# GpSimd's program reordered: key stacks between the first layer's weight splits, the last layer's first splits after the second batch's queries

## The diff under test

The split function takes a second function that it calls within its rounds. The key stack is cut in three: `key_parts` (the subtraction for the router's bias, the high and low parts of the keys) after round 2 of the first layer, `stack_keys(0)` after round 3 and `stack_keys(1)` after round 4, each between the down split of that round and the up split of the next. In the last layer the low parts of the second batch's queries and a fill of zeros, which stood between rounds 1 and 2, go ahead of round 0; the gate's rests stay ahead of round 2. The first layer's loop on GpSimd is unrolled.

```diff
-            def split(s, up, down, between=None):
+            def split(s, up, down, beside):
                 def body(j):
                     for i in range(s.body):
                         slot = i % 2
                         r = j * s.body + i
-                        if s is s1 and known(j) and i == 2:
-                            between()
+                        if s is s1 and known(j):
+                            beside(r)
                         pool.wait_ge(s.loaded[slot], j * (8 * s.body) + (i // 2) * 16 + 16)
                         wait(pool, s.up_read, (r - 1) * s.per)
                         if s is s1 and known(j) and i < 2:
                             pool.wait_ge(s0.down, s0.units)
                         split_part(slot, slice(0, up), s.up_split, r * 2)
                         wait(pool, s.down, (r - 1) * s.per)
                         split_part(slot, slice(up, down), s.down_split, r * 2)
-                s.run(pool, body)
-
-            def stack_keys():
+                        if s is s0:
+                            beside(r)
+                if s is s0:
+                    for j in range(s.rounds // s.body):
+                        body(j)
+                else:
+                    s.run(pool, body)
+
+            def key_parts():
                 ...
-                for b in range(B):
-                    for g in range(GROUPS):
-                        step(pool.tensor_tensor(
                 ...
-            def between():
+
+            def stack_keys(b):
+                for g in range(GROUPS):
+                    step(pool.tensor_tensor(
                 ...
+            def queries1_low():
                 ...
                 pool.memset(parts1[:, :, :, :], 0.0).then_inc(parts1_zeroed, 1)
-                gate_rests()
 ...
-            split(s0, 2 * HID0, 3 * HID0)
-            stack_keys()
-            split(s1, ROW_GROUPS * P, 2 * ROW_GROUPS * P, between)
+            def beside_first(r):
+                if r == 2:
+                    key_parts()
+                if r in (3, 4):
+                    stack_keys(r - 3)
+
+            def beside_last(r):
+                if r == 0:
+                    queries1_low()
+                if r == 2:
+                    gate_rests()
+
+            split(s0, 2 * HID0, 3 * HID0, beside_first)
+            split(s1, ROW_GROUPS * P, 2 * ROW_GROUPS * P, beside_last)
```

More of the change, by code:

```diff
@@ L453, in stack_keys @@
                                         ALU.subtract))
-                for b in range(B):
-                    for g in range(GROUPS):
-                        step(pool.tensor_tensor(
[L457 to L464, removed]
-            def between():
+            def stack_keys(b):
+                for g in range(GROUPS):
+                    step(pool.tensor_tensor(
+                        k_stack[0:STACK, b, g * HG:(g + 1) * HG, :],
+                        k3_part[:, g, b, :].bitcast(F32).unsqueeze(1).broadcast_to([STACK, HG, C]),
+                        const[0:STACK, HMASK:HMASK + HG].unsqueeze(2).broadcast_to([STACK, HG, C]), ALU.mult))
+                pool.tensor_tensor(k_stack[STACK:P, b, :, :],
+                                   const[STACK:P, HSEL:HSEL + H].unsqueeze(2).broadcast_to([P - STACK, H, C]),
+                                   const[STACK:P, ONES:ONES + 1].unsqueeze(2).broadcast_to([P - STACK, H, C]), ALU.mult)\
+                    .then_inc(k_stack_ready, 1)
+                pool.wait_ge(k_stack_ready, b + 1)
+            def queries1_low():
                 mid = slice(HG * D, 2 * HG * D)
```

## What the kernel has to compute

```python
x = x + _L0_xattn_ref(ctx, _layernorm(x), conv_w, conv_b, 256, 256, 4)      # shift and a strided convolution
x = x + _L0_ffn_ref(_layernorm(x), router_w, router_b, W, V, W_out)         # 8 experts, top 2, hidden 256
    # a = xin @ W[e]; b = xin @ V[e]; y = a * (b * sigmoid(b)) @ W_out[e]; out[tok] += y * w
x = x + _L1_xattn_ref(_layernorm(x), ctx, ctx, Wq, bq, Wk, bk, Wv, bv, Wo, bo)  # 16 heads of 8, 77 keys
    # attn = softmax(qh @ kh.T * 8 ** -0.5); out = (attn @ vh) @ Wo.T + bo
x = x + _L1_ffn_ref(_layernorm(x), ...)                                     # 160 experts, top 8, inner 64
    # h1 = silu(x @ w_gate[e].T) * combine; routed = h1 @ w_down[e].T; plus a shared expert
```

## Baseline

| | |
|---|---|
| median of 3 runs | 471.31 us (469.05 to 476.19) |
| the profiled execution: own time, span | 470.62 us, 468.8 us |
| mean granted TensorE clock | 0.937 |
| busy: PE, DVE, ACT, POOL | 407.4, 385.0, 292.8, 182.8 us |
| chain that ended last | PE 73%, DVE 19%, issue 4%, DMA 2%, ACT 1% |
| 40 to 103 us: PE, DVE, POOL busy; clock | 62.22, 55.12, 24.89 us; 1.00 |
| 103 to 125 us: the same | 14.58, 18.32, 20.25 us; 0.87 |
| 125 to 150 us: the same | 17.69, 20.16, 14.61 us; 0.77 |
| 150 to 180 us: the same | 26.97, 18.53, 0.06 us; 0.88 |
| `h_lo<-hw,h_hi` on DVE, mean of 192 | 775 ns |

### Profiler output for the unedited kernel

One profiled execution on the slowest core, in us unless ns is written; L12 is line 12 of the kernel. 1 busy time (PEld: TensorE's weight loads), 2 busy tenths in 40 slices (PEclk: granted clock), 3 DMA queues, 4 the chain that ended last, 5 costly groups with the idle time before them and its releaser, 6 DMA issues.

```text
span 468.8 us, 6899 instructions
## 1 busy us (share of the span) xinstructions
PE 407.4 (87%) x1830; PEld 290.9 (62%) x1830; DVE 385.0 (82%) x702; ACT 292.8 (62%) x483; POOL 182.8 (39%) x152
## 2 busy tenths in 40 slices
PE   0489999997477998658879999999999999999994
PEld 0366777774253445456657777777777777777772
DVE  0888988889795756858998888888888888888885
ACT  1136544443267572556667787887888887887781
POOL 3361254359936000522314444444444444444300
PEclk9958999999687897769999999999999999999999
DMA  3610121103000000001011111111111111111001
GB/s 111 185 34 1 35 67 38 34 1 95 22 23 0 1 1 1 0 1 48 9 41 48 48 50 48 50 48 48 48 48 48 48 46 37 25 43 41 0 0 45
DMA packets 11615, 17.75 MB, mean 38 GB/s; under 512 B 3892, under 2 KB 7884, under 8 KB 11596
## 3 DMA queue, kind: packets, MB, share of 16 engines
q1 hardware_dynamic: 11596, 17.53, 12.4%
HBM read 17.00 MB, written 0.52 MB: 37 GB/s over the span
## 4 chain that ended last, share of the span: by engine, by line
PE 73%; DVE 19%; issue 4%; DMA 2%; ACT 1%; SPq 0%; DVEq 0%; ACTq 0%
PE psum L1019 21%; PE psum L1021 19%; PE psum L1020 19%; DVE h_lo L827 4%; DVE xn L695 3%; PE psum L1120 3%; PE psum L1226 2%; DMA shifted<-x 2%; PE psum L1257 2%; DVE hw L821 2%; DVE stats L683 1%; DVE nmax L879 1%; PE psum L1199 1%; PE psum L1114 1%; DVE gate L994 1%
## 5 line engine op out<-in xcount | busy, mean ns | idle before, releaser
L827 DVE TENSOR_TENSOR h_lo<-hw,h_hi 128x512 fp32r<-128x512 f32 x192 | 148.8, 775 | 2.5 <-ACT h_hi L572 0.4
L572 ACT ACTIVATE h_hi<-hw 128x512 fp32r<-128x512 f32 x192 | 121.1, 631 | 37.0 <-PE psum L1021 20.9
L418 POOL TENSOR_TENSOR w_hi<-raw,const 128x512 fp32r<-128x512 f32 (+1 forms) x56 | 61.0, 1089 | 188.3 <-PE psum L1021 182.1
L1019 PE MATMUL psum<-xT_hi,w_hi 128*128 128x512 f32 x224 | 94.8, 423 | 0.0
L542 ACT ACTIVATE silu_out<-psum 128x512 f32<-128x512 f32 x112 | 66.9, 598 | 36.1 <-PE psum L1021 34.9
L1021 PE MATMUL psum<-xT_hi,w_lo 128*128 128x512 f32 x224 | 89.2, 398 | 0.0
L1020 PE MATMUL psum<-xT_lo,w_hi 128*128 128x512 f32 x224 | 89.1, 398 | 0.0
L422 POOL TENSOR_TENSOR w_lo<-raw,w_hi 128x512 fp32r<-128x512 f32 (+1 forms) x56 | 80.8, 1443 | 4.4
L1019 PE MATMUL psum<-h_hi,w_hi 128*128 128x512 f32 x192 | 79.0, 411 | 3.8 <-DVE h_lo L827 3.7
L1021 PE MATMUL psum<-h_hi,w_lo 128*128 128x512 f32 x192 | 76.1, 396 | 0.0
L1020 PE MATMUL psum<-h_lo,w_hi 128*128 128x512 f32 x192 | 75.8, 395 | 0.0
(11 more groups left out here) (183 smaller groups left out, 392.1 us busy)
## 6 DMA issues: line engine op xcount, KB each, us to landing
raw<-w_in SPq DMA_DIRECT2D x20, 512.0 KB, 3.5
raw<-w_in SPq DMA_DIRECT2D x8, 384.0 KB, 3.1
par<-split_in SPq DMA_DIRECT2D x1, 801.0 KB, 6.4
sel<-sel_in SPq DMA_DIRECT2D x20, 32.0 KB, 1.8
resid<-x SPq DMA_DIRECT2D x1, 512.0 KB, 5.4
out<-resid SPq DMA_DIRECT2D x2, 256.0 KB, 2.4
shifted<-x SPq DMA_DIRECT2D x2, 128.0 KB
conv_w_sb<-conv_w SPq DMA_DIRECT2D x1, 256.0 KB, 4.6
```

The source lines that it names most:

```text
L418: pool.tensor_tensor(w_hi[slot][:, cols], raw[slot][:, cols], const[:, ONES:ONES + 1].broadcast_to([P, cols.stop - cols.start]), ALU.mult)\
L572: act.activation(h_hi[v % NH][:, :], hw[:, v % 2, :], ACT.Copy).then_inc(s.hi, 1)
L827: dve.tensor_tensor(h_lo[v % NH][:, :], hw[:, v % 2, :], h_hi[v % NH][:, :].bitcast(F32), ALU.subtract).then_inc(s.lo, 1)
L1019: mm(dst, wh, rh, start=start, stop=False)
```

## Forecast, written ahead of the run

TensorE was taken to bound the first layer, its matmuls gapless. From 471.3 us, adding 11.3 of stalls and 1 of lower clock and subtracting 7.8 given back made 475.8 us, range 468.5 to 482.5.

## Timing with the edit

Change in run time: +2.5%.

The kernel takes 484.63 us (median of 6 runs, 483.0 to 485.48) against 471.25 us before (6 runs, 469.05 to 476.19). The two medians are 13.4 us apart; the ratio, estimated from the runs that do not lie over 1.5% above the fastest of their kernel, is 1.0252 with an interval of 1.0205 to 1.03, so the kernel is slower by 2.5%. The profiled execution took 483.0 us, its span is 481.2 us, 12.4 us longer than the one before.

A forecast was written before the change was run, and what follows sets the result against it.

The forecast's parts named there:

- given back behind the first layer: Behind the first layer, where GpSimd falls silent: earlier drain, faster next layernorm and small change together save 7.8 us.
- The stalls: First layer: three key-stack pieces exceed 1.6 us of slack, so TensorE stalls about 2, 5 and 4.5 us; 11.3 us lost.
- The clock after a stall: First layer: a stall of 5 us may drop TensorE's granted clock for some microseconds; 1 us added.
- a slower way: First layer: half clock after two long stalls plus slowed h_lo add 5 to 6 us, 481.5 us; over 2% slower: 0.20.
- The drain of the first layer: End of first layer: h_lo without the key stack beside it and fewer lower-clock matmuls end the drain some 4 us earlier.
- The next layernorm: Layernorm after the first layer: four xn need about 1.2 us instead of 4.46 with GpSimd idle, giving 3.2 us.
- Small change: Unspecified small savings behind the first layer, counted with the drain and layernorm gains to reach 7.8 us.
- The moved splits cost nothing: At 150 to 160 us, the last layer's moved splits fall where the chain is TensorE's and should cost nothing.

## Looking back

### Why the prediction was wrong

It forecast 475.8 us, 1% slower, between 468.5 and 482.5, with slower by over 2% at 0.20. Measured were 484.6 us, 2.5% slower. The main cause is shown: the three pieces of the key stack stand between a down split and the next up split on GpSimd, where only 1.6 us are free, so that TensorE waits 1.93, 4.49 and 3.72 us for a split weight in the first layer; with restarts and half clock after the longer two, rounds 2 to 7 take 15.1 us more. Two steps of the forecast failed: it gave the clock behind the stalls 1 us where it took 4.2, and it counted 7.8 us as given back behind the first layer where 3.9 came back, above all because it took the moved splits of the last layer to cost nothing. With the key stack moved alone the kernel took 484.64 us; with the same work in five pieces behind the up split instead it took 469.23 us, and no such wait was left. Point by point:

- **The stalls.** TensorE was to wait where a piece of the stack is longer than the slack. Forecast was 16.1 us of stack less three times 1.6 us of slack, 11.3 us. The mechanism held and the size was near: the trace shows 10.1 us.
- **The clock after a stall: this is the single term that missed most.** It was put down as 1 us; a slower way, in which half clock after the two long stalls and a slower VectorE cost 5 to 6 us more, was seen and left out of the sum. The matmuls behind the waits of 4.49 and 3.72 us came every 0.43 us in place of 0.23, the 1.2 GHz level in place of 2.4, and that cost 4.2 us; 0.8 us of restarting was not in the sum. The row for it was there before the change: a matmul behind an idle time of 1.68 us at the end of the first layer already ran at the lower level, and the ones behind it follow every 0.43 us:

```profile
116.15 0.80 PE L1019 MATMUL psum<-h_hi,w_hi 128*128 128x512 f32 x1 [1.68 <-DVE h_lo L827]
116.75 0.63 PE L1020 MATMUL psum<-h_lo,w_hi 128*128 128x512 f32 x1
117.17 0.63 PE L1021 MATMUL psum<-h_hi,w_lo 128*128 128x512 f32 x1
```

  The Trainium skill ("TensorE: Matmul & The Clock Gate", Part 1) says that the clock is gated by how busy the array has been lately. The trace agrees as far as it goes: in rounds 2 to 7 the spacing is 0.23 us or, behind two of the three waits only, 0.43 us. VectorE's `h_lo`, slower beside the stack, added no wait of its own: all of TensorE's waits in these rounds are for `w_lo`.
- **The drain of the first layer.** Forecast -4 us. The time from the last down split to the copy of the layer's output fell from 15.8 to 12.6 us, -3.2.
- **The next layernorm.** It was to be faster with GpSimd silent. Forecast -3.2 us, measured -3.3: four `xn` went from 4.46 to 1.12 us. With the splits put back ahead of the queries they took 4.46 us again.
- **"Small change" of 0.6 us.** There was none. The first batch's queries took 0.6 us more, with eleven of their twelve matmuls at half clock in place of eight.
- **The moved splits cost nothing.** This step failed. The stage from the fill of zeros to the next activations took 43.97 us in place of 41.98; with only the splits moved 44.16, and with the splits left where they were 41.92. That is about 2 us: the four kernels with moved splits took 43.8 to 44.2 us there, the two without 41.9 and 42.0. Little of it seems to be VectorE's own delay (one cast of `nmax_pad` took 0.81 us in place of 0.17); the rest goes with a clock that came back later, in the windows 0.50, 0.50, 0.52 against 0.50, 0.80, 1.00. That it is the splits which hold the clock down isn't isolated from what comes with them: a burst of loads (108 GB/s in one window, where before there were none) and another timing of the matmuls. With only these splits moved, the kernel took 472.06 us against 471.81; of the 3.4 us it was ahead at the fill, 1.2 were left at the next activations, and its profile lost some 1.7 behind them.
- **The rest.** Behind that stage another 2.2 us were lost in the profile (from `xT_lo` to the end 282.5 us against 280.3), with a stretch of half clock near 251 us. All four experiments have such a stretch in the last layer's stream, also the fastest of them, and the one profile of before has none while its runs spread from 468.2 to 476.3 us. So this isn't laid at the change, and how often it comes in the kernel before stays open.

In sum: +15.1 in the rounds, -3.2 and -3.3 behind them, +0.6, +2.0 and +2.2 later, -1.0 ahead of round 2 (where kernels with the same code there differ by as much), is 12.4 us, the difference between the two spans. The forecast had +12.3 for the rounds, which took 2.8 more, because each stall was priced at its wait and the clock at a fourth of what it took; and it had -7.8 behind them, where -3.9 came (-3.2, -3.3, +0.6, +2.0). With the first miss alone the sum would have been 478.6 us, inside the range; both together reach its upper end, 482.5. What lies beyond are the +2.2 and -1.0, which no run lays at the change, and 1 us by which the medians are further apart than the two profiles.

### What to carry to other kernels

Idle time of a helper engine is not one pool: look at which wait it stands behind. GpSimd was idle 4.2 to 4.5 us in every round, but only between the up split and the down split; the gap between the down split and the next up split had 1.6 us of slack, and what a piece of work put there took beyond that was paid by TensorE. The same work behind the up split cost nothing: that kernel, with the last layer's splits moved as well, took 469.23 us against 471.81 (ratio 0.9951, interval 0.9919 to 0.9983). When a sum has stalls of the busiest engine, add the restart and the matmuls at half clock for each stall (here 5.0 us on 10.1 us of waiting).

### What the runs showed of the hardware

- VectorE is slowed beside GpSimd only in some operations. In the first layer's drain `h_lo`, which subtracts two SBUF tiles, took up to 1.86 us beside GpSimd's tensor_tensor and 0.68 to 0.69 without it; `hw`, with one operand in PSUM, stayed at 0.67 to 0.69 in both. The lines of before, VectorE's and GpSimd's:

```profile
105.29 0.68 DVE L821 TENSOR_TENSOR hw<-oT,psum 128x512 f32<-128x512 f32 x1
105.89 1.86 DVE L827 TENSOR_TENSOR h_lo<-hw,h_hi 128x512 fp32r<-128x512 f32 x1
106.00 1.20 POOL L448 TENSOR_TENSOR k_part<-k,const 96x616 fp32r<-96x616 f32 x1
```

  The Trainium skill ("SBUF — State Buffer", SBUF: two separate sides) says that VectorE and GpSimd share a port pair as an exclusive lock, which a VectorE operation with two SBUF inputs takes part in against a GpSimd operation that reads SBUF; the trace agrees: this `h_lo` was 1.18 us longer, beside a GpSimd operation of 1.20. The layernorm's tensor_scalar took 4.46 us for four in place of 1.12.
- In otherwise dense matmuls, an idle time of 1.93 us on TensorE was once followed by full clock (63.98 us of the kernel after), and times of 1.94 and 1.87 us were each followed by eight matmuls at half clock, 3.7 us long (65.75 and 99.94 us of the kernel with the stack in five pieces at the place of the change). The same length of stall has two prices; what decides between them stays open.
- Key-stack operations beside VectorE in full stream cost it up to 1.0 us in one `h_lo` (1.70 us at 57.99 us of the kernel after, 0.69 undisturbed). With the pieces behind the up split the rounds still took 9.37 us; VectorE was busy 55.12 us of the 63 from 40 to 103 us before, so it had idle time to take this up.
